# Low rank rows of a fused attention and expert kernel: another layout of their DRAM buffer, another order of the opening's small steps

### Which function is being tuned?

```python
h    = silu(cond @ W1.T + b1)
gate = sigmoid(h @ W2.T + b2)              # one row of 256 per sequence
u    = x * (1 + gate)                      # the kernel's form of the multi-level transform
x    = x + causal_softmax_attention(u, Wq, Wk, Wv) @ Wo.T

xw       = gelu(layernorm(cond) @ w1 + b1) @ w2 + b2    # 32 x 4096
x_a, x_b = split(xw).reshape(32, 256, RANK)             # RANK = 8
layer    = base + einsum("bdr,bkr->bdk", x_a, x_b)      # one matrix per sequence
x2       = x + einsum("btc,bco->bto", x, layer)
# then: layernorm, grouped causal attention over sequences, projection,
# layernorm, router, top 2 of 8 experts with capacity, expert FFN, scatter add
```

### What was edited?

The buffer `stack_rows` gets the shape (side, part, 128, 512), so that a store writes 128 rows as they stand in the buffer on chip; each sequence is read back by two transfers of 12 rows in place of one of 24, and the rows' order in `stack` and `stackC` becomes (half of the rank, part, quarter). On VectorE the gate is made before the copy of `Wc`. The splits of `Wc` and the casts of the tables stay behind the low part of `uT`, and the work on the query bias, `wqkv` and the router weights moves behind them. TensorE waits for the parts of `Wa` alone before the first product of step 0, and for the rest of the weights before its scores. The bias product takes another PSUM bank.

```diff
--- before.py
+++ after.py
@@ -392,7 +392,7 @@
         self.x12 = nc.dram_tensor("x12_rows", (T, S, D + WIDE), F32, kind="Internal").ap()
         self.routes = nc.dram_tensor("route_rows", (S, STACK, E), F32, kind="Internal").ap()
 
-        self.stacks = nc.dram_tensor("stack_rows", (S, 2, STACK, D), F32, kind="Internal").ap()
+        self.stacks = nc.dram_tensor("stack_rows", (2, STACK // RANK, P, D * RANK * S // P), F32, kind="Internal").ap()
         self.slots = nc.dram_tensor("slot_rows", (E * N + BT, ROW), F32, kind="Internal").ap()
 
 
@@ -499,7 +499,7 @@
         cond_stats, cond_mv, seed = small[:, 0:6], small[:, 8:10], small[:, 16:17].bitcast(I32)
         tmp = small[:, 12:16].rearrange("p (k n) -> p k n", n=1)
         ps = [*pa, *pb, *pc, *pd]
-        at_condnT, at_h, at_h2, at_gate, at_bqkv = ps[1], ps[0], ps[4], ps[0], ps[1]
+        at_condnT, at_h, at_h2, at_gate, at_bqkv = ps[1], ps[0], ps[4], ps[0], ps[7]
         at_Wa, at_Wc, at_xw = ps[2], ps[3], ps[4:6]
         prepared, stacked, stack_blank = sem("prepared"), sem("stacked"), sem("stack_blank")
         XW = 2 * HALF // CHUNK
@@ -513,7 +513,7 @@
         xw_added, xw_low_did = sem("xw_added"), sem("xw_low_did")
         AT = {}
         for set_, names in ((pe_set, "h condnT h2 Wa gate_in Wc bqkv route_in xw_in"), (act_set, "exp1 exp2 gelu xw_high"),
-                            (dve_set, "blank condn z1 aeT hs wqkv z2 gate route weights wqkv_parts")):
+                            (dve_set, "blank condn z1 aeT hs wqkv z2 gate Wa_parts weights route wqkv_parts")):
             for n, name in enumerate(names.split()):
                 AT[name] = set_, n + 1
 
@@ -567,15 +567,20 @@
                 if k == 1:
                     sp.wait_ge(folding, FOLDS["C_low"])
                     for part, c in enumerate((ch_[:].bitcast(F32), cl_[:], ch_[:].bitcast(F32))):
-                        sp.dma_start(pr.routes[:, part * RANK:(part + 1) * RANK, :],
-                                     c.rearrange("s (r e) -> s r e", r=RANK)).then_inc(routes_moved, 16)
+                        rows = slice(part * QUARTERS, (part + 1) * QUARTERS)
+                        sp.dma_start(pr.routes.rearrange("s (m k) e -> s m k e", m=2)[:, :, rows, :]
+                                     .rearrange("s m q e -> s m (q e)"),
+                                     c.rearrange("s (m n) -> s m n", m=2)).then_inc(routes_moved, 16)
                     sp.wait_ge(routes_moved, 16 * 3)
                     sp.dma_start(stackC[0:STACK], pr.routes.rearrange("s k e -> k s e")).then_inc(routes_moved, 16)
                 if has(k):
                     for u in places:
                         after(sp, pe_did["extra"], k - 1, u)
-                        sp.dma_start(stack[u][0:STACK], pr.stacks[seq(k, u)].rearrange("a k n -> k a n")
-                                     ).then_inc(stack_in[u], 16)
+                        for m in range(2):
+                            rows = slice(m * STACK // 2, (m + 1) * STACK // 2)
+                            sp.dma_start(stack[u][rows],
+                                         pr.stacks.rearrange("a k (q b) (m n) -> b m (k q) a n", b=S, m=2)[seq(k, u), m]
+                                         ).then_inc(stack_in[u], 16)
                 if has(k):
                     for u in places:
                         after(sp, dve_did["x1"], k - 1, u)
@@ -605,9 +610,8 @@
             for side, parts in enumerate(((xw_high, xw_high, xw_low), (xw_high, xw_low, xw_high))):
                 sp.wait_ge(xw_low_did, side + 1)
                 for k, part in enumerate(parts):
-                    rows = pr.stacks[:, side, k * RANK:(k + 1) * RANK, :]
-                    sp.dma_start(rows.rearrange("b (q m) n -> q b (m n)", q=QUARTERS),
-                                 part[:, side * CHUNK:(side + 1) * CHUNK].bitcast(F32)).then_inc(stacked, 16)
+                    sp.dma_start(pr.stacks[side, k], part[:, side * CHUNK:(side + 1) * CHUNK].bitcast(F32)
+                                 ).then_inc(stacked, 16)
             sp.wait_ge(stacked, 16 * 6)
             sp.wait_ge(stack_blank, U1 + 1)
             pipeline(step, 0, I1 + 2)
@@ -687,7 +691,8 @@
                 for r in range(RANK):
                     for c in range(DC):
                         b = (r % 2 * DC + c) * QUARTERS + r // 2
-                        ins = t.matmul(at_C[0:S, r * E:(r + 1) * E], xwT[:, b * S:(b + 1) * S], pr.wroute[:, c, :],
+                        to = (r % 2 * QUARTERS + r // 2) * E
+                        ins = t.matmul(at_C[0:S, to:to + E], xwT[:, b * S:(b + 1) * S], pr.wroute[:, c, :],
                                        start=(c == 0), stop=(c == DC - 1))
                 ins.then_inc(folding, 1)
 
@@ -734,7 +739,7 @@
             def layer_products(k):
 
                 for u in places:
-                    pe.wait_ge(stack_in[u], 16 * k)
+                    pe.wait_ge(stack_in[u], 16 * 2 * k)
                     if k == 1:
                         pe.wait_ge(stack_blank, U1)
                     after(pe, act_did["q"], k - 3, u)
@@ -751,7 +756,7 @@
                 if has(k - 1) and k > 1:
                     layer_products(k)
                 if k == 0:
-                    pe.wait_ge(*at("weights"))
+                    pe.wait_ge(*at("Wa_parts"))
                 if k == 2:
                     pe.wait_ge(*at("wqkv_parts"))
                 if has(k):
@@ -788,6 +793,8 @@
                         after(pe, dve_did["x1"], k - 1, u)
                         after(pe, dve_did["layer"], k - 1, U1 - 1)
                         turns(pc[u], lambda r, c: x12[u][:, r, c * P:(c + 1) * P]).then_inc(pe_did["x1T"], 1)
+                if k == 0:
+                    pe.wait_ge(*at("weights"))
                 if has(k):
                     for u in places:
                         after(pe, dve_did["qT"], k, u)
@@ -1035,23 +1042,10 @@
             for c in range(DC):
                 ins = v.tensor_scalar(z[:, c, :], at_gate[:, c * S:(c + 1) * S], gate_b2[:, c:c + 1], None, ALU.add)
             ins.then_inc(dve_set, 1)
+            sigmoid_rest("exp2")
+            v.tensor_scalar(pr.gate[:], ez, 1.0, None, ALU.add).then_inc(dve_set, 1)
             dve.wait_ge(*at("Wc"))
             ch.link(v.tensor_copy(Wc.rearrange("p c n -> p (c n)"), at_Wc[:]))
-            sigmoid_rest("exp2")
-            v.tensor_scalar(pr.gate[:], ez, 1.0, None, ALU.add).then_inc(dve_set, 1)
-            dve.wait_ge(*at("bqkv"))
-            ch.step(v.tensor_copy(pr.bqkv[:], at_bqkv[:, 0:2 * (DC + 1)].rearrange("p (m k) -> p m k", k=2)[:, :, 1]))
-            for c in range(DC):
-                ch.step(v.tensor_scalar(wqkv[:, c, :], wqkv[:, c, :], ln1[:, 0, c:c + 1], None, ALU.mult))
-            ch.wait()
-            dve.wait_ge(*at("route_in"))
-            wait_loads(dve, "gate")
-            ch.step(v.tensor_copy(pr.route_bias[:], at_route[:, 0:E]))
-            ch.link(v.tensor_scalar(route_mean[:], at_route[:, E:2 * E], -1.0 / D, None, ALU.mult))
-            for c in range(DC):
-                ch.step(v.scalar_tensor_tensor(pr.wroute[:, c, :], pr.wroute[:, c, :], ln2w[:, c:c + 1], route_mean[:],
-                                               ALU.mult, ALU.add))
-            ch.wait()
             dve.sem_inc(dve_set, 1)
             dve.wait_ge(*at("gate"))
 
@@ -1168,6 +1162,20 @@
             ch.step(v.tensor_copy(pr.trir[:], pr.cst[:, C_TRI:C_TRI + P]))
             ch.step(v.tensor_copy(pr.identb[:], pr.ident))
             ch.step(v.tensor_copy(pr.identr[:], pr.ident))
+            ch.wait()
+            dve.sem_inc(dve_set, 1)
+            dve.wait_ge(*at("bqkv"))
+            ch.step(v.tensor_copy(pr.bqkv[:], at_bqkv[:, 0:2 * (DC + 1)].rearrange("p (m k) -> p m k", k=2)[:, :, 1]))
+            for c in range(DC):
+                ch.step(v.tensor_scalar(wqkv[:, c, :], wqkv[:, c, :], ln1[:, 0, c:c + 1], None, ALU.mult))
+            ch.wait()
+            dve.wait_ge(*at("route_in"))
+            wait_loads(dve, "gate")
+            ch.step(v.tensor_copy(pr.route_bias[:], at_route[:, 0:E]))
+            ch.link(v.tensor_scalar(route_mean[:], at_route[:, E:2 * E], -1.0 / D, None, ALU.mult))
+            for c in range(DC):
+                ch.step(v.scalar_tensor_tensor(pr.wroute[:, c, :], pr.wroute[:, c, :], ln2w[:, c:c + 1], route_mean[:],
+                                               ALU.mult, ALU.add))
             ch.wait()
             dve.sem_inc(dve_set, 1)
             pipeline(step, 0, 1)
```

### What did one profiled run look like?

The page is one execution under the profiler, slowest core; times in us unless marked ns, Lnnn a source line. Parts: engine busy times, 40 slices in busy tenths (PEclk is TensorE's granted clock), DMA queues, the critical chain, the costliest instruction groups (busy, mean ns, idle before and its releaser), DMA issues. The chain is left out here.

```text
span 1156.9 us, 25067 instructions
## 1 busy us (share of the span) xinstructions
PE 1079.8 (93%) x8056; PEld 995.8 (86%) x8056; DVE 911.0 (79%) x2299; ACT 808.8 (70%) x1834; POOL 549.2 (47%) x504
## 2 busy tenths in 40 slices
PE   7769999999999889999999998899999999999995
PEld 6669999999999768877878786788999999999995
DVE  5448778778778569999999988998778777777872
ACT  1327767777777569888888887756757777777761
POOL 0002212122122214378877776488865635554756
PEclk9969999999999999999999999999999999999998
DMA  8224335335333113344544567478777878776864
GB/s 298 68 87 129 116 115 156 115 115 171 107 102 104 40 54 95 100 135 147 166 149 145 149 212 238 114 188 228 195 191 197 200 187 202 193 186 163 189 131 60
DMA packets 119219, 171.81 MB, mean 149 GB/s; under 512 B 14485, under 2 KB 90165, under 8 KB 119093
## 3 DMA queue, kind: packets, MB, share of 16 engines
q1 hardware_dynamic: 92500, 136.00, 37.1%
q0 software_dynamic: 26592, 34.24, 16.1%
HBM read 104.04 MB, written 67.97 MB: 149 GB/s over the span
## 5 line engine op out<-in xcount | busy, mean ns | idle before, releaser
L1491 POOL DMA_INDIRECT out_rows<-y,row x142 | 238.8, 1681 | 154.4 <-DVE y L2145 62.6
L183 PE MATMUL gh<-w2h,hh 128*128 128x256 f32 x568 | 161.6, 285 | 4.6 <-issue 2.6
L185 PE MATMUL gh<-w2h,hl 128*128 128x256 f32 x568 | 161.4, 284 | 0.0
L184 PE MATMUL gh<-w2l,hh 128*128 128x256 f32 x568 | 161.4, 284 | 0.0
L1685 ACT ACTIVATE xh<-gs,ln 128x512 fp32r<-128x512 f32 (+1 forms) x78 | 53.5, 736 | 107.6 <-PE gs L191 107.6
L1461 POOL DMA_INDIRECT slot_rows<-kept,slot x104 | 107.8, 1036 | 28.8 <-issue 28.5
L183 PEld LDWEIGHTS gh<-w2h,hh 128*128 128x128 f32 x568 | 109.6, 193 | 6.7 <-issue 5.5
L184 PEld LDWEIGHTS gh<-w2l,hh 128*128 128x128 f32 x568 | 109.7, 193 | 1.1
L185 PEld LDWEIGHTS gh<-w2h,hl 128*128 128x128 f32 x568 | 109.6, 193 | 0.0
L967 POOL TENSOR_TENSOR layer_low<-whole,layer_high 128x528 fp32r<-128x528 f32 x32 | 41.7, 1324 | 139.0 <-ACT layer_high L885 139.0
L2038 DVE TENSOR_TENSOR hl<-h,hh 128x512 fp32r<-128x512 f32 (+1 forms) x156 | 91.2, 636 | 6.9 <-ACT h L1706 4.9
(11 more groups left out here) (391 smaller groups left out, 3877.9 us busy)
## 6 DMA issues: line engine op xcount, KB each, us to landing
w1e<-in_moe_w SPq DMA_DIRECT2D x39, 512.0 KB, 5.9
w2e<-in_moe_w SPq DMA_DIRECT2D x39, 512.0 KB, 3.8
xr<-slot_rows SPq DMA_DIRECT2D x32, 532.0 KB, 5.5
xg<-x_rows SPq DMA_DIRECT2D x62, 260.0 KB
x_rows<-x SPq DMA_DIRECT2D x32, 264.0 KB, 2.8
xT<-in_xT SPq DMA_DIRECT2D x32, 256.0 KB, 2.7
x<-in_x SPq DMA_DIRECT2D x32, 256.0 KB, 3.5
out_rows<-res SPq DMA_DIRECT2D x64, 128.0 KB, 2.4
```

The lines of the kernel that those rows point to most:

```text
L183: nc.tensor.matmul(out, at_a(ah), at_b(bh), start=first, stop=False, skip_group_check=True)
L184: nc.tensor.matmul(out, at_a(ah), at_b(bl), start=False, stop=False, skip_group_check=True)
L185: return nc.tensor.matmul(out, at_a(al), at_b(bh), start=False, stop=last, skip_group_check=True)
L1491: g.indirect_dma_start(out=out, out_offset=bass.IndirectOffsetOnAxis(ap=row[m % NR][:, t:t + 1], axis=0), in_=y[m % 2][:, t, :], in_offset ...
```

### How fast was the old version?

| what | value |
|---|---|
| time, median of 3 runs | 1162.34 us (1162.04 to 1163.17) |
| the profiled execution's own time | 1158.65 us |
| its span, mean granted clock | 1156.9 us, 0.979 |
| PE, DVE, ACT, POOL busy in the span | 93%, 79%, 70%, 47% |
| 10 to 20 us: PE busy, clock, DMA share, GB/s | 10.00 us, 1.00, 1.04, 387 |
| 50 to 60 us: PE busy, clock, DMA share, GB/s | 2.93 us, 0.84, 0.26, 102 |
| 60 to 70 us: PE busy, clock, DMA share, GB/s | 4.50 us, 0.50, 0.45, 141 |
| 70 to 80 us: PE busy, clock, DMA share, GB/s | 7.79 us, 0.58, 0.27, 66 |
| 100 to 140 us: PE busy, clock | 40.00 us, 1.00 |

### What did the forecast say?

TensorE was taken to bound the kernel at 93% of the span, except in the opening, whose gains should move the end. 4.8 (order) + 13 (stores) - 0.7 (issues) = 17.1 us, so 1145 us, range 1140 to 1151.

### What happened to the run time?

Change in run time: -1.5%.

The changed kernel takes 1143.53 us (median, 1142.12 to 1146.76) against 1162.19 us (1158.03 to 1163.17) before, on the same chip. The medians lie 18.7 us apart; the ratio over the runs is 0.985, with a 95% interval of 0.9818 to 0.9882, which is 17 us (14 to 21) faster. The span of the profiled execution fell from 1156.9 to 1140.3 us, by 16.6.

A forecast was written before the change was run, and what follows sets the result against it.

The forecast's parts named there:

- the store's outermost dimension of four quarters: Low rank stores: 4 of 16 engines, one per quarter; 128 rows would use all, about 6 us for 19.15, gaining 13.
- 4.8 us, carried to the stores: Opening's new order on VectorE and TensorE: a gain of 4.8 us, carried to the low rank stores.
- 3.3 were forecast: VectorE in the opening: the gate, put ahead of the copy of Wc, falls into idle time, about 3.3 us earlier.
- the first product of step 0 follow the bias products directly: TensorE in the opening: with work taken off its first wait, this product can start 4.4 us earlier.
- the half clock after the old 4.39 us wait: TensorE after its wait for the weights' semaphore before step 0: the half clock goes too; no separate size given.
- The bias work on VectorE, put at about 1 us: Opening: the bias work then stands before VectorE's first low part of qT, costing about 1 us.
- 0.7 us for two more issues: Chain from first read to router's rows: longer by 0.7 us, two more issues at 0.37 us each.
- The remaining wait for the router's rows, put at some 4 us: TensorE in the opening, after the faster stores: a wait of some 4 us for the router's rows remains.
- The forecast's rival, a slower kernel: Stores stay at four engines; extra reads cost 11.8 us over 16 steps, against 4.8 gained: 1169 us; chance of slower 0.02.

### Why was the prediction right, and where its steps were not?

**The main cause: the stores of the low rank rows now use all 16 DMA engines.** The prediction took the store's outermost dimension of four quarters for the limit, and 6 us in place of 19.15 for six stores, a gain of 13. Stored as 128 rows, they took 6.29 us in place of 19.15 from the first issue to the first read, a gain of 12.86: the rate rose from a flat 102 GB/s to 333 to 410, the queue's share of the 16 engines' time from 23% to 67%, and the packets under 512 B, which fit one completion for each engine, from 4 to 16 for each store. With the new buffer alone the kernel took 1146.94 us against 1160.62. With the old scattered layout, but each store issued as four of 32 rows, it took 1153.71, and the rows were ready 5.57 us earlier although 24 issues at 0.51 us each then set the pace: the same places in DRAM, reached by all engines, were no longer slow.

**The opening's order: the amount was near, two steps to it were not right.** The prediction took 4.8 us, carried to the stores; the first store was issued 5.14 us earlier, also with the order changed alone (5.15 us). At the end that order alone was worth 3.4 us (1.5 to 5.1), 1157.25 us against 1160.62. The gate came 3.40 us earlier, where 3.3 were forecast. The prediction let the first product of step 0 follow the bias products directly; in fact TensorE waited another 1.41 us for the low part of uT. It also let the half clock after the old 4.39 us wait go; that clock came all the same. Two windows of the changed kernel (the stretch, its length, busy us and count of PE, of its weight loads, PEld, and of DVE, ACT and POOL, then the granted clock, the DMA share and GB/s):
```profile
22.00:24.00 2.00, 2.00 (x12) 2.00 (x11) 1.82 (x7) 0.17 (x1) 0.00 (x0) 0.50 0.99 373
24.00:26.00 2.00, 1.93 (x11) 1.73 (x10) 1.36 (x7) 0.44 (x2) 0.00 (x0) 0.66 1.02 403
```
The clock stands at 0.50, the lower of its two levels, and then at 0.66 in the mean; most of the 24 products of step 0's q took 0.41 us, as they did before, and not 0.28. What made up for both is something the prediction did not see, so that its amount came out in part by luck: two unchanged products ahead of the stretch ended earlier. Timelines of TensorE, before:
```profile
14.96 1.75 PE L629 MATMUL pa<-pz,kept 128*128 128x32 f32 x8
16.53 3.76 PE L629 MATMUL pb<-nrm,x 128*128 128x256 f32 x8
...
21.50 1.04 PE L659 MATMUL pc<-wroute,vecs 128*128 128x8 f32 x8
```
and after:
```profile
14.88 1.10 PE L633 MATMUL pa<-pz,kept 128*128 128x32 f32 x8
15.82 1.97 PE L633 MATMUL pb<-nrm,x 128*128 128x256 f32 x8
...
18.89 1.04 PE L663 MATMUL pc<-wroute,vecs 128*128 128x8 f32 x8
```
The product for Wc took 1.97 us in place of 3.76, and the bias products behind it ended at 19.93 in place of 22.54. Had they ended at 22.54 again, the first product could not have started at 21.34, but 1.2 us later at the earliest (an estimate from these rows). The bias work on VectorE, put at about 1 us, cost TensorE at most the 0.56 us for which it waited ahead of the scores. With one wait for all weights put back into the changed kernel, the first store was issued 2.3 us later, so the separate wait brought a little less than half of the 5.1 us.

**The reads in halves cost 0.16 us in this pair of traces, and more in others.** The prediction added 0.7 us for two more issues; four reads took 1.54 us to issue where two took 0.74, but from the last store of the router's rows to their read-back the queue waited 1.68 us (50.55 to 52.23) in place of 3.06 (67.13 to 70.19), and the chain from the first read to the router's product grew by 0.16 us (9.16 to 9.32). That is the least of three: with the new buffer alone the chain took 9.67 us, with one wait for all weights put back 9.95, and in the other two kernels with the old reads 9.01 and 9.24. The forecast 0.7 lies within this spread. The remaining wait for the router's rows, put at some 4 us, was 4.12.

**The forecast's rival, a slower kernel, did not come about.** It had the stores stay at four engines and the two more reads in each step hold up the queue by 0.74 us. The stores did not stay so, and from the first router's product to the last product of the low rank rows the opening took 315.3 us after (54.38 to 369.7) and 315.8 before (72.22 to 388.0).

**In the two profiled executions the gain reached the end but for 2 us.** The opening kept 18.3 us to its last low rank product, and 16.4 are left at the first softmax of the second function. Between the two lies a fall of the clock that the execution before did not have. Before, and after (the same columns as above):
```profile
393.00:398.00 5.00, 3.76 (x31) 3.76 (x32) 3.56 (x6) 2.51 (x6) 2.10 (x2) 1.00 0.01 3
```
```profile
370.00:375.00 5.00, 3.18 (x20) 2.94 (x20) 3.51 (x9) 2.63 (x5) 0.83 (x1) 0.85 0.62 213
375.00:380.00 5.00, 4.52 (x21) 4.12 (x21) 3.78 (x6) 1.57 (x4) 1.74 (x2) 0.50 0.01 3
```
TensorE had waited 1.49 and 0.40 us for VectorE just ahead of it, in both kernels alike, and only after did the clock fall to its lower level. It is not the change's doing as far as the traces tell: from the first router's product to the first softmax the profiled execution before took 348.8 us, and all five others, two of which had the old buffer, 350.0 to 350.7. The execution before is the exception; why its clock did not fall there stays open.

### What carries over to other kernels?

Where a store runs at a flat rate far below what other transfers reach in the same trace, look at its outermost dimension and at the number of small completion packets for each transfer: four quarters outermost meant 4 engines and 102 GB/s, 128 rows meant 16 and up to 410. Choose the buffer's shape in DRAM so that the write is 128 rows, and let the reads, which have slack, pay for the rearrangement; cutting the transfer into more pieces also frees the engines, but then the issues set the pace (24 in 12.27 us here). An earlier start ahead of a slow transfer adds to a faster transfer as long as both lie on one chain: here the two alone brought 3.4 and 13.2 us, and both together 17.

### What did the runs show that was not expected?

The product for Wc took 3.76 us in all three profiled kernels with the old order of the opening and 1.97 us in all three with the new one, though nothing ahead of it on TensorE was changed; already the second group of products, near 4.9 us, took 1.91 to 1.92 us in the three with the old order and 1.08 to 1.33 in the others. The recorded clock does not show this: it stands at 1.00 from 16 to 18 us in both. In the three new ones it falls to 0.50 between 8 and 14 us and is back at 1.00 by 16, while in the old ones it stands at 1.00 throughout. The product for Wa just before, of the same shape as that for Wc, takes 3.76 us in all six. Before:
```profile
11.41 3.76 PE L629 MATMUL pb<-kept 128*128 128x256 f32 x8
```
```profile
11.00:14.00 3.00, 3.00 (x9) 2.55 (x10) 0.43 (x1) 0.00 (x0) 0.00 (x0) 1.00 1.04 397
16.00:18.00 2.00, 2.00 (x8) 1.73 (x8) 1.37 (x4) 0.54 (x2) 0.00 (x0) 1.00 1.03 412
```
and after:
```profile
11.33 3.76 PE L633 MATMUL pb<-kept 128*128 128x256 f32 x8
```
```profile
11.00:14.00 3.00, 3.00 (x9) 2.50 (x9) 0.43 (x1) 0.00 (x0) 0.00 (x0) 0.50 1.03 393
16.00:18.00 2.00, 2.00 (x13) 1.79 (x12) 1.61 (x6) 0.62 (x2) 0.00 (x0) 1.00 1.03 414
```
With the new order 3.76 us goes with 0.50 and 1.97 with 1.00, so 3.76 is the product's time at the lower level, and the recorded 1.00 of the old order does not fit its products up to 20 us. The Trainium skill, "TensorE: Matmul & The Clock Gate", section "What's actually happening", states that the throttled level is the default and that activity releases it. If the old order's clock stood at the lower level from the start and its record only began at 1.00, the durations would follow; no run here shows that. Nor is it shown that the order is the cause: three traces stand against three, one for each kernel, and why the order should matter to products ahead of it stays open.
